# The front of a macaron layer reordered: x before the weights, norms on two engines, constant matmuls, two pieces of the shared expert ahead of the tile loop

## The chip, the cores and the metric

One core of a Trainium2 chip runs the whole program. The metric is the device time of one execution in microseconds (us). The kernel before took 502.56 us in the median of 3 runs (502.23 to 504.35).

## What is computed

Three blocks follow one another on x (4 batches of 512 tokens, 256 features, float32), each as a residual on the layer-normed x: half a mixture-of-experts block, an attention block with 3 heads, half the same mixture again.

```python
x = x + 0.5 * ffn(layernorm(x))
x = x + attn(layernorm(x))
x = x + 0.5 * ffn(layernorm(x))

def ffn(x):                      # 16 experts, 2 per token, F = 128
    scores = sigmoid(x @ gate_w)
    selected = top_k(scores + expert_bias, 2)
    weights = scores at selected, divided by their sum
    shared = (silu(x @ shared_gate_w) * (x @ shared_up_w)) @ shared_down_w
    routed = sum over selected e of weights[e] * ((silu(g_e) * u_e) @ experts_down[e])
    return shared + routed
```

## The kernel before, in words

Each engine has its own hand-written program; the order of the work is the order in which those programs are written, and semaphores join them. Every product is made in three float32r matmuls (`three_pass`, L428): an operand is cut into a high part (a cast, on ScalarE) and a low part (a subtraction, on VectorE or GpSimd).

The part that the change touches is the first block up to the first tiles of its expert loop.

- **Loads** (`sp_program`, L2330 to L2347): SyncE issues x of batch 0, two packs of weights, x of batches 1 to 3, then more packs. There are 17 packs (the shared expert is pack 0), in six staging buffers that are used again once a pack has been split. ScalarE casts the high part of every pack (L938); VectorE splits the low part of packs 0, 1, 2, 14, 15, 16 (L1276), GpSimd that of the others (L2019).
- **Front**: VectorE takes the statistics of a batch (`front_stats`, L1316), GpSimd makes shift and rstd (`front_rstd`), ScalarE writes the normed rows (`front_norm`, L962), TensorE turns two rows of tiles at a time (`front_turn`, L477, 8 of them: 4 transposes each), ScalarE and VectorE split the result (`front_hi`, `front_lo`), and TensorE forms the router logits of a batch (`front_router`) and turns the sigmoids back (`turn_scores`).
- **Routing**: VectorE picks the two experts for tokens of batches 0 and 1, then of 2 and 3 (`choose`, from L1391); TensorE counts them (`rank_tokens`, L561); VectorE works out slots (`list_tiles`, L1553 to L1595), a one-hot of tiles (`pick_tile`, L1601) and of lanes (`pick_lanes`, L1608, four chunks); ScalarE multiplies the tile one-hot by the token number (16 activations, L989); TensorE sums them into the gather list (`index_tokens`); VectorE copies it out (`indexed`, L1620). Only then can GpSimd gather rows of normed tokens (`load`, L2145).
- **Shared expert**: batches 0 and 1 are done in the front (`shared_gu`, `shared_y`); batches 2 and 3 in four pieces of 256 tokens (`piece_gu`, `piece_y`) between steps of the tile loop.
- **Tile loop** (`ffn`, L687 on TensorE): 47 tiles of 128 gathered token rows. A step s turns the rows of tile s (L438), makes gate and up of tile s-1, turns the product of tile s-3 (L718) and makes the output of tile s-4. Between steps come the pieces, the folds of attention weights (`fold`) and late splits.

SyncE, ScalarE, VectorE and GpSimd take their lists strictly in turn; on TensorE too a matmul that waits holds those behind it.

## Time and profile before

| what | before |
|---|---|
| median of 3 runs | 502.56 us |
| the profiled execution | 501.38 us |
| its span, first to last instruction | 500.1 us |
| TensorE matmul busy | 439.3 us (88%) |
| VectorE busy | 341.6 us (68%) |
| ScalarE busy | 270.1 us (54%) |
| GpSimd busy | 277.0 us (55%) |
| mean granted TensorE clock | 0.961 of 2.4 GHz |

The span is the stretch that the trace covers; the profiled execution's own time is 1.3 us above it. Times in the rows below are counted from the span's start. A matmul's line is that of the helper that issues it, so a group is told apart by its operands: `xn_all` are normed rows, `gate_sp` the router, `x_front` and `xT` turned normed rows, `raw` gathered rows, `v_sp` the shared expert's product.

### The profile page before, as it was taken

To read this page: it belongs to the slowest core of one execution; us is meant where nothing else is said; L and a number is where in the kernel's file an instruction comes from. 1 tells how busy PE (TensorE), PEld (TensorE's weight loads), DVE (VectorE), ACT (ScalarE), POOL (GpSimd) and SP (SyncE) were. 2 spreads that over 40 slices of the span, in tenths; PEclk is the share of its full clock that TensorE was granted. 3 is DMA by queue.
4 is the path that set the end of the run, shared out by engine and by line. 5 is a ranking of instruction groups with operands and counts; after the bars stand their busy time and mean duration, and the time that the engine had idled before them with its cause. 6 is when DMAs were issued, how large, how long until landed. Compare 5 with 4: busy or idle time off the path is not lost. (4 is left out here: it accounts for less than half of the span.)

```text
span 500.1 us, 10186 instructions
## 1 busy us (share of the span) xinstructions
PE 439.3 (88%) x2963; PEld 392.6 (78%) x2963; DVE 341.6 (68%) x1068; ACT 270.1 (54%) x728; POOL 277.0 (55%) x322
## 2 busy tenths in 40 slices
PE   1676799998889999999999999989979879999982
PEld 1345699998877889978888888978868677899962
DVE  5579676565774765367557775675685788777778
ACT  4886356665666545445444454535435654677750
POOL 5383855446753853475425746748657167366660
PEclk9987599999999999999999999999998989999995
DMA  8662256554662200021000201104001556466967
GB/s 293 251 216 83 82 180 208 183 169 145 190 155 72 76 2 1 2 63 33 24 10 22 65 22 54 58 1 145 30 23 68 161 193 224 150 196 194 306 220 252
DMA packets 44468, 60.33 MB, mean 121 GB/s; under 512 B 6080, under 2 KB 36800, under 8 KB 44416
## 3 DMA queue, kind: packets, MB, share of 16 engines
q1 hardware_dynamic: 34688, 37.11, 23.2%
q0 software_dynamic: 7584, 20.98, 13.5%
q10 hardware_dynamic: 2144, 1.60, 1.0%
q8 instruction: 27, 0.44, 0.4%
q14 instruction: 25, 0.20, 0.2%
HBM read 34.75 MB, written 24.91 MB: 119 GB/s over the span
## 5 line engine op out<-in xcount | busy, mean ns | idle before, releaser
L2185 POOL TENSOR_TENSOR e_sp<-raw,e_sp 128x512 fp32r<-128x512 f32 x48 | 62.3, 1298 | 64.7 <-ACT e_sp L1215 63.9
L432 PE MATMUL bank<-v_sp,e_sp 128*128 128x256 f32 x576 | 77.7, 285 | 2.4 <-DVE x_sb L1771 2.0
L432 PEld LDWEIGHTS bank<-v_sp,e_sp 128*128 128x128 f32 x576 | 75.0, 192 | 6.2 <-issue 2.8
L432 PE MATMUL bank<-g_sp,xT 128*128 128x512 f32 x288 | 75.9, 399 | 0.3 <-DVE g_sp L1757 0.3
L1236 ACT ACTIVATE raw<-bank,softmax_row 128x512 f32<-128x512 f32 x48 | 33.2, 692 | 54.9 <-DVE softmax_row L1934 54.5
L2145 POOL DMA_INDIRECT raw<-xn_dram,gather_at x47 | 45.6, 970 | 31.1 <-PE bank L438 24.9
L2110 POOL DMA_INDIRECT pair_dram<-raw,slot_i x47 | 46.0, 980 | 26.7 <-ACT raw L1101 23.4
L432 PEld LDWEIGHTS bank<-g_sp,xT 128*128 128x128 f32 x288 | 52.2, 191 | 9.9 <-DVE g_sp L1757 0.7
L432 PE MATMUL bank<-w_hi,e_sp 128*128 x188 | 51.4, 297 | 0.8 <-DVE e_sp L1740 0.8
L1934 DVE TENSOR_REDUCE softmax_row<-bank 128x1 f32<-128x512 f32 x48 | 32.9, 686 | 25.0 <-PE bank L432 24.5
L1740 DVE TENSOR_TENSOR e_sp<-bank,e_sp 128x128 fp32r<-128x128 f32 x94 | 27.2, 289 | 33.1 <-ACT e_sp L1071 33.0
L432 PE MATMUL bank<-w_hi,xt_late 128*128 x188 | 46.1, 308 | 1.9 <-DVE xt_late L1744 1.2
L1950 DVE SCALAR_TENSOR_TENSOR v_sp<-bank,softmax_row,v_sp 128x256 fp32r<-128x256 f32 x48 | 23.2, 484 | 35.1 <-ACT v_sp L1246 35.1
L432 PE MATMUL bank<-b_sp,xT 128*128 128x256 f32 x288 | 44.2, 289 | 3.1 <-DVE v_sp L1950 2.8
L432 PE MATMUL bank<-w_hi,xT 128*128 x188 | 45.9, 307 | 0.7 <-DVE xT L1744 0.6
L432 PEld LDWEIGHTS bank<-b_sp,xT 128*128 128x128 f32 x288 | 37.9, 190 | 5.5 <-DVE v_sp L1950 4.9
L1089 ACT ACTIVATE raw<-bank 128x128 f32<-128x128 f32 x94 | 26.2, 279 | 25.0 <-PE bank L432 24.8
L432 PEld LDWEIGHTS bank<-w_hi,e_sp 128*128 128x128 f32 x188 | 35.8, 191 | 3.3 <-issue 2.0
L1071 ACT CAST e_sp<-bank 128x128 fp32r<-128x128 f32 x94 | 25.4, 270 | 21.0 <-PE bank L718 20.8
L432 PE MATMUL bank<-xT,a_sp 128*128 128x512 f32 x144 | 35.6, 394 | 0.5 <-DVE xT L1695 0.5
L432 PEld LDWEIGHTS bank<-w_hi,xt_late 128*128 128x128 f32 x188 | 33.0, 193 | 3.3 <-issue 2.9
L1750 DVE TENSOR_TENSOR raw<-raw,bank 128x128 f32<-128x128 f32 x94 | 27.0, 287 | 12.0 <-ACT raw L1089 8.2
(310 smaller groups left out, 1103.4 us busy)
## 6 DMA issues: line engine op xcount, KB each, us to landing
stage<-slab_dram SPq DMA_DIRECT2D x47, 136.0 KB
y_dram<-stage SPq DMA_DIRECT2D x47, 128.0 KB, 2.5
late_pair<-pair_dram SPq DMA_DIRECT2D x16, 256.0 KB, 4.4
slab_dram<-stage SPq DMA_DIRECT2D x17, 136.0 KB
stage<-in_w_pack SPq DMA_DIRECT2D x6, 384.0 KB, 5.1
stage_more<-in_w_pack SPq DMA_DIRECT2D x6, 384.0 KB, 3.5
x_sb<-in_x SPq DMA_DIRECT2D x4, 512.0 KB, 7.4
xn_dram<-xn_all SPq DMA_DIRECT2D x4, 512.0 KB, 5.0
```

Source lines behind the costliest of these rows:

```text
L432: m = pe.matmul(dst, lhs[k][l], rhs[k][r], start=(first and k == 0 and i == 0), stop=(last and k == n - 1 and i == 2), skip_group_check=True)
L1071: act.copy(ht_rows[:, v % 2, 0], bank[HT_BANK][:, 0:P]).then_inc(s_hT_hi, 1)
L1089: act.activation(h_buf[:, g % 2, :], bank[GU_BANKS[g % 2]][:, 0:F], ACT.Silu).then_inc(s_silu, 1)
L1236: act.activation(e32[:, i, :], bank[S_BANKS[i]][:], ACT.Exp, bias=row_max[:, i, :], accum_out=row_sum[:, i, :]).then_inc(s_exp, 1)
L1740: dve.tensor_tensor(ht_rows[:, v % 2, 1], bank[HT_BANK][:, 0:P], ht_rows[:, v % 2, 0].bitcast(F32), ALU.subtract).then_inc(s_hT_lo, 1)
L1750: dve.tensor_tensor(h_buf[:, g % 2, :], h_buf[:, g % 2, :], bank[GU_BANKS[g % 2]][:, F:GU], ALU.mult).then_inc(s_act, 1)
L1934: dve.tensor_reduce(row_max[:, i, :], bank[S_BANKS[i]][:], AX, ALU.max, negate=True).then_inc(s_max, 1)
L1950: dve.scalar_tensor_tensor(out=v_sp[:, i, 1, :], in0=bank[V_BANK][:, 0:H], scalar=row_inv[:, i, :], in1=v_sp[:, i, 0, :].bitcast(F32), op0 ...
L2110: pool.indirect_dma_start(pair_dram, bass.IndirectOffsetOnAxis(ap=tile_id[:, j % (TOPK * NT):j % (TOPK * NT) + 1].bitcast(U32), axis=0), y ...
L2145: pool.indirect_dma_start(row_buf[0][:, n % ROWS, :], None, xn_dram, bass.IndirectOffsetOnAxis(ap=gather_at[:, n:n + 1], axis=0)).then_inc ...
L2185: pool.tensor_tensor(e_sp[:, i, 1, :], e32[:, i, :], e_sp[:, i, 0, :].bitcast(F32), ALU.subtract).then_inc(s_e_lo, 1)
```

## The change

1. **Loads.** x of batches 0 and 1 are issued first, then pack 0, then x of batches 2 and 3, then packs 1 to 6.
2. **Statistics and norms.** VectorE takes the statistics of all four batches before it splits pack 1. ScalarE norms batches 0 to 2, in twos between the high parts; VectorE norms batch 3 (`last_norm`, four rows), and GpSimd makes no shift for it.
3. **Constant matmuls.** `keep_busy` issues 36 float16 matmuls of 512 columns on constants: 24 before the first turn, 12 between turns. They write a PSUM bank that is free then.
4. **TensorE's order in the routing.** `shared_gu(0, 0)` moves ahead of the second `rank_tokens`, and two pieces move ahead of the first tile: `piece_gu(0)` ahead of `index_tokens`, `piece_gu(1)` behind `shared_y(0, 0)`. Their second halves stay in the loop, at steps 3 and 6 in place of 6 and 13.
5. **VectorE's order in the routing.** The token number is multiplied into the tile one-hot by one VectorE instruction in place of the 16 on ScalarE. `shared_mul(0, 1)` moves behind `indexed`. The routing weights are begun ahead of the loop and ended after its first low part.
6. **Splits.** GpSimd splits pack 12 ahead of the first gather; only pack 13 stays between gathers 2 and 3.
7. **Loop steps.** Pieces 2 and 3 come at steps 16 and 24 in place of 17 and 24, folds at 8, 13, 22, 29, 33 in place of 8, 15, 22, 29, 32.

```diff
-    FOLD_STEPS = (8, 15, 22, 29, 32)
+    FOLD_STEPS = (8, 13, 22, 29, 33)
-    PIECE_STEPS = (3, 10, 17, 24)
+    PIECE_GUS = {16: 2, 24: 3}
+    PIECE_SILUS = {1: 0, 4: 1, 17: 2, 25: 3}
+    PIECE_TURNS = {2: 0, 5: 1, 18: 2, 26: 3}
+    PIECE_YS = {3: 0, 6: 1, 19: 2, 27: 3}
+    PIECE_SINKS = {4: 0, 7: 1, 20: 2, 28: 3}
...
+            def keep_busy(n):
+                for _ in range(n):
+                    pe.matmul(bank[FRONT_BANK][:], ones[:], before[:].unsqueeze(1).to_broadcast([P, BANK // P, P]),
+                              start=True, stop=True, skip_group_check=True)
...
             pe.wait_ge(s_const, 1)
+            keep_busy(24)
             front_turn(0)
+            keep_busy(2)
             front_turn(1)
+            keep_busy(4)
             for b in range(1, B):
                 front_turn(2 * b)
+                keep_busy(2)
                 front_turn(2 * b + 1)
                 front_router(0, b - 1)
...
             rank_tokens(0, False)
+            pe.wait_ge(s_pair_lo, FRONT_PAIRS)
+            shared_gu(0, 0)
             rank_tokens(0, True)
-            shared_gu(0, 0)
             shared_gu(0, 1)
             pack_experts()
+            piece_gu(0)
             index_tokens(0)
             shared_y(0, 0)
+            piece_gu(1)
...
             split_weight(0)
+            front_norm(0, 0, 4)
+            front_hi(0, 0)
+            front_norm(1, 0, 2)
+            front_hi(0, 1)
+            front_norm(1, 2, 4)
+            front_hi(0, 2)
+            front_norm(2, 0, 2)
+            front_hi(0, 3)
+            front_norm(2, 2, 4)
             split_weight(1)
-            front_norm(0)
-            front_norm(1)
-            front_hi(0, 0)
-            front_hi(0, 1)
-            front_norm(2)
...
+            def last_norm(i):
+                dve.wait_ge(s_front_pow, B)
+                for t in range(ACT_ROWS + i, ACT_ROWS + i + 2):
+                    norm_rows(xn_all[:, t, :], t).then_inc(s_last_norm, 1)
...
-                dve.tensor_tensor(pick_tile[:], tile_row.unsqueeze(1).unsqueeze(1).to_broadcast(shape),
-                                  tile_sb[:].rearrange("p k t -> p t k").unsqueeze(3).to_broadcast(shape),
-                                  ALU.is_equal).then_inc(s_picked, 1)
+                flat = pick_tile[:].rearrange("p t k n -> p t (k n)")
+                chained(dve.tensor_tensor(pick_tile[:], tile_row.unsqueeze(1).unsqueeze(1).to_broadcast(shape),
+                                          tile_sb[:].rearrange("p k t -> p t k").unsqueeze(3).to_broadcast(shape),
+                                          ALU.is_equal))
+                dve.tensor_tensor(flat, flat, token_no[:].unsqueeze(2).to_broadcast([P, NT, TOPK * TILE_COLS]),
+                                  ALU.mult).then_inc(s_token, 1)
...
             pick_lanes(3)
-            shared_mul(0, 1)
             shared_lo(0, 0)
             indexed(0)
-            run(routing_weights(0, 0, NT))
+            first_weights = routing_weights(0, 0, NT)
+            next(first_weights)
+            shared_mul(0, 1)
             shared_sink(0, 0)
             shared_lo(0, 1)
...
                 if n == 0:
                     pool.wait_ge(s_xn_out, 16 * B)
-                    pool.wait_ge(s_wlo_pool, splits_by(LAST_SPLIT - 2, False))
+                    pool.wait_ge(s_wlo_pool, splits_by(LAST_SPLIT - 1, False))
...
             load_x(0)
+            load_x(1)
             load_weight(0)
-            load_weight(1)
-            for b in range(1, B):
-                load_x(b)
-            for n in range(2, STAGES):
+            load_x(2)
+            load_x(3)
+            for n in range(1, STAGES):
                 load_weight(n)
```

TensorE around the second count, before (`choice` are the picked experts, `w_hi` and `w_lo` with `x_front` the shared expert's gate and up for batch 0, `columns` the packing of experts):

```order
L567 MATMUL bank<-half_tile,ones 128x32
L571 MATMUL bank<-choice,ones 128x128
...
L571 MATMUL bank<-choice,ones 128x16
L432 MATMUL bank<-x_front,w_hi 128x512 x2
L432 MATMUL bank<-x_front,w_lo 128x512
...
L595 MATMUL bank<-ident,columns 1x48
L616 MATMUL bank<-pick_tile,pick_lane 128x48 x32
L432 MATMUL bank<-w_hi,v_sp 128x256
```

and after (lines are shifted; the rows with `xT` of 256 columns are piece 0):

```order
L588 MATMUL bank<-choice,ones 128x144
L440 MATMUL bank<-x_front,w_hi 128x512 x2
L440 MATMUL bank<-x_front,w_lo 128x512
...
L584 MATMUL bank<-half_tile,ones 128x32
L588 MATMUL bank<-choice,ones 128x128
...
L612 MATMUL bank<-ident,columns 1x48
L440 MATMUL bank<-xT,w_hi 128x256 x2
L440 MATMUL bank<-xT,w_lo 128x256
...
L633 MATMUL bank<-pick_tile,pick_lane 128x48 x32
L440 MATMUL bank<-w_hi,v_sp 128x256
```

The twelve matmuls of batch 0's gate and up now stand between the two counts, so the second count waits for them, and twelve of piece 0 stand ahead of the gather list.

VectorE from the tile one-hot to the gather list, before (`top_at` is the list of experts, `v_sp` the low part of the shared product):

```order
L1601 TENSOR_TENSOR pick_tile<-tile_at,tile_sb 128x1536
L1608 TENSOR_TENSOR pick_lane<-bank,lane 128x1024
L1616 TENSOR_SCALAR top_at<-bank 1x48
L1608 TENSOR_TENSOR pick_lane<-bank,lane 128x1024
L1336 TENSOR_TENSOR bank<-bank,xn 128x512
L1608 TENSOR_TENSOR pick_lane<-bank,lane 128x1024 x2
L1336 TENSOR_TENSOR bank<-bank,raw 128x512
L1340 TENSOR_TENSOR v_sp<-bank,v_sp 128x512
L1620 CAST gather_at<-bank 128x48
```

and after:

```order
L1635 TENSOR_TENSOR pick_tile<-tile_at,tile_sb 128x1536
L1638 TENSOR_TENSOR pick_tile<-pick_tile,token_no 128x1536
L1644 TENSOR_TENSOR pick_lane<-bank,lane 128x1024
L1652 TENSOR_SCALAR top_at<-bank 1x48
L1644 TENSOR_TENSOR pick_lane<-bank,lane 128x1024
L1366 TENSOR_TENSOR bank<-bank,xn 128x512
L1644 TENSOR_TENSOR pick_lane<-bank,lane 128x1024 x2
L1370 TENSOR_TENSOR v_sp<-bank,v_sp 128x512
L1656 CAST gather_at<-bank 128x48
```

One instruction of 1536 elements came in ahead of the lanes, and one of 512 (with `raw`) left the stretch.

VectorE in the loop's first steps, after (`xT` the low parts of gathered rows, `weight` the routing weights, `x_sb` the shared expert's sink, `w_lo` a late pack, the row with `raw` of 256 elements piece 0):

```order
L1786 TENSOR_TENSOR xT<-bank,xT 128x256
L1672 TENSOR_REDUCE weight<-route 128x32
...
L1680 SCALAR_TENSOR_TENSOR weight<-weight,total_w 128x16 x2
L1786 TENSOR_TENSOR xT<-bank,xT 128x256
L1792 TENSOR_TENSOR raw<-raw,bank 128x128
L1382 SCALAR_TENSOR_TENSOR x_sb<-bank,x_sb 128x512 x2
L1301 TENSOR_TENSOR w_lo<-stage,w_hi 128x768
L1388 TENSOR_TENSOR bank<-bank,raw 128x256
L1786 TENSOR_TENSOR xT<-bank,xT 128x256
```

Before, the weights stood ahead of the first of these rows and the piece's multiply came three steps later.

## Rows read from the trace of the kernel before

**Rows 1.** Busy time by stretch: us, PE, PEld, DVE, ACT, POOL, clock, DMA share, GB/s.

```profile
75.00:87.50 12.50, 12.50 (x105) 12.25 (x104) 8.06 (x24) 8.43 (x30) 6.24 (x7) 1.00 0.68 208
```

**Rows 2.** Timeline of ScalarE, first 28 us: start, duration, engine, line, operation.

```profile
9.76 2.07 ACT L962 ACTIVATE xn_all<-x_sb,shift,rstd 128x256 f32<-128x256 f32 x4 [1.67 <-POOL shift L2041]
...
26.47 1.07 ACT L968 CAST g_sp<-bank 128x512 fp32r<-128x512 f32 x2
27.43 0.85 ACT L938 CAST w_hi<-stage_more 128x768 fp32r<-128x768 f32 x1
```

**Rows 3.** Timeline of VectorE, 8 to 50 us.

```profile
8.76 1.41 DVE L1280 BATCH_NORM_STATS2 stats<-x_sb 128x6 f32<-128x256 f32 x4 [0.48 <-DMA x_sb<-in_x]
...
28.64 0.29 DVE L1391 TENSOR_TENSOR route<-bank,bias_sb 128x128 f32<-128x128 f32 x1 [0.26 <-PE bank L518]
...
36.05 0.20 DVE L1553 TENSOR_SCALAR bank<-bank 128x32 f32<-128x32 f32 x1 [0.62 <-PE bank L571]
...
40.96 1.75 DVE L1601 TENSOR_TENSOR pick_tile<-tile_at,tile_sb 128x1536 f16<-128x1536 f16 x1
...
49.52 0.18 DVE L1620 CAST gather_at<-bank 128x48 uint32<-128x48 f32 x1
49.64 1.07 DVE L1624 CAST slot_i<-slot 128x32 int32<-128x32 f32 x1
```

**Rows 4.** Timeline of TensorE, 10 to 42 us.

```profile
10.99 2.01 PE L484 MATMUL bank<-ident,xn_all 128*128 128x128 f32 x8 [10.99 <-ACT xn_all L962]
...
19.48 2.91 PE L432 MATMUL bank<-x_front,gate_sp 128*16 128x512 f32 x6
22.19 1.91 PE L484 MATMUL bank<-ident,xn_all 128*128 128x128 f32 x8
...
25.78 1.09 PE L484 MATMUL bank<-ident,xn_all 128*128 128x128 f32 x8
...
35.79 1.20 PE L432 MATMUL bank<-x_front,w_hi 128*128 128x512 f32 x2
...
41.06 0.64 PE L432 MATMUL bank<-xT,w_hi 128*128 128x512 f32 x2
```

**Rows 5.** Timeline of GpSimd, 2 to 53 us.

```profile
2.75 0.29 POOL L2012 TENSOR_SCALAR_AFFINE_SELECT before<-before 128x128 f16<-128x128 f16 x1
...
39.04 1.84 POOL L2019 TENSOR_TENSOR w_lo<-stage_more,w_hi 128x768 fp32r<-128x768 f32 x1
48.85 1.82 POOL L2019 TENSOR_TENSOR w_lo<-stage_more,w_hi 128x768 fp32r<-128x768 f32 x1 [7.97 <-ACT w_hi L938]
51.55 1.22 POOL L2145 DMA_INDIRECT raw<-xn_dram,gather_at  x1 [0.87 <-POOL w_lo L2019]
```

**Rows 6.** Timeline of TensorE, 49 to 73 us.

```profile
49.65 0.58 PE L432 MATMUL bank<-w_hi,v_sp 128*128 128x256 f32 x1 [0.69 <-DVE v_sp L1340]
...
54.56 0.69 PE L438 MATMUL bank<-ident,raw 128*128 128x128 f32 x2 [1.98 <-DMA raw<-xn_dram,gather_at]
...
62.20 0.27 PE L718 MATMUL bank<-ident,raw 128*128 128x128 f32 x1
...
63.26 0.38 PE L432 MATMUL bank<-w_hi,xT 128*128 x1 [0.57 <-DVE xT L1744]
...
72.22 0.27 PE L718 MATMUL bank<-ident,raw 128*128 128x128 f32 x1
```

**Rows 7.** Timeline of VectorE, 51 to 63 us.

```profile
51.34 0.69 DVE L1630 TENSOR_REDUCE weight<-route 128x32 f32<-128x512 f32 x1
...
52.94 1.28 DVE L1352 SCALAR_TENSOR_TENSOR x_sb<-bank,x_sb 128x512 f32<-128x512 f32 x2
...
55.69 0.42 DVE L1744 TENSOR_TENSOR xT<-bank,xT 128x256 fp32r<-128x256 f32 x1
...
61.84 0.95 DVE L1276 TENSOR_TENSOR w_lo<-stage,w_hi 128x768 fp32r<-128x768 f32 x1
62.70 0.42 DVE L1744 TENSOR_TENSOR xT<-bank,xT 128x256 fp32r<-128x256 f32 x1
```

More of the change, by code:

```diff
@@ L520, in turn_scores, with shared_gu @@
                 m.then_inc(s_score_t, 1)
-            def shared_gu(r, b):
+            def shared_gu(r, b, halves=(0, 1)):
                 c = r * B + b
@@ L540, in shared_gu @@
                     pe.wait_ge(s_xt_lo, DONE[1])
-                for half, done in ((0, s_sg), (1, s_su)):
+                for half in halves:
+                    done = (s_sg, s_su)[half]
                     if c == B and half == 1:
@@ L1867, in dve_program @@
             dve.tensor_tensor(gate_sp[:, 1], gate_raw[:], gate_sp[:, 0].bitcast(F32), ALU.subtract).then_inc(s_gate_lo, 1)
-            split_weight(1)
-            front_stats(2)
-            front_lo(0, 0)
-            front_stats(3)
-            for n in range(1, 4):
-                front_lo(0, n)
+            split_weight(0)
+            front_stats(2)
+            front_stats(3)
+            front_lo(0, 0)
+            front_lo(0, 1)
+            front_lo(0, 2)
+            last_norm(0)
+            front_lo(0, 3)
+            last_norm(2)
+            split_weight(1)
+            front_lo(0, 4)
+            front_lo(0, 5)
             split_weight(2)
-            for n in range(4, FRONT_PAIRS):
-                front_lo(0, n)
+            front_lo(0, 6)
+            front_lo(0, 7)
             run(choose(0, 0, SPLIT_AT))
@@ L1898, in between1 @@
             def between1(s):
+                if s == 0:
+                    run(first_weights)
                 if s == 1:
@@ L2169, in pool_program @@
             for n in range(NW):
-                if n not in DVE_SPLITS and n < LAST_SPLIT - 1:
+                if n not in DVE_SPLITS and n < LAST_SPLIT:
                     split_weight(n)
```

138 lines of the change are left out of this document (78 added, 60 removed).

## The prediction, made before the changed kernel was run

> **What bounds the kernel now.** I read the busy time by stretch first, then the timelines of the engines over the first 75 us, and followed who waits for whom. In the tile loop TensorE is busy in 12.50 of 12.50 us [rows 1], so what is taken out of TensorE's list there, or brings the loop forward, comes off the end; nothing behind the loop is timed by a clock of its own. Ahead of the loop one chain sets the pace: ScalarE's first norms at 9.76 and its last cast at 26.47, ending 27.54 [rows 2]; VectorE's first choice at 28.64, its slots from 36.05, the tile one-hot at 40.96 and the gather list at 49.52 [rows 3]; GpSimd's first gather at 51.55 [rows 5]; TensorE's first tile at 54.56 and the product turned in step 3 at 62.20 [rows 6]. The reader is to see TensorE's two speeds beside it: eight transposes take 2.01 and later 1.09 us, and two matmuls of 512 columns 1.20 at 35.79 and 0.64 at 41.06 [rows 4]. The first of each is the 1.2 GHz level, the second 2.4 GHz. The chain's end, from 49.65, runs at half again: 0.58 us for 256 columns [rows 6].
>
> **The change, part by part.** All times are counted in the profiled execution.
>
> *Loads.* The second batch's statistics waited 0.48 us for x [rows 3]; with x of batch 1 second in the queue that goes. Pack 0 comes later, but ScalarE sat idle for 1.67 us ahead of its first norm [rows 2], which covers it. The first norm hangs on x of batch 0, first in both orders: it stays at 9.76.
>
> *Constants.* The last constant is written at 3.04 (2.75 + 0.29) [rows 5]. Twelve matmuls of 512 columns take 5.27 us at half clock (35.79 to 41.06) [rows 4], 0.44 each, so 0.22 at full. The clock had risen by the end of those 5.27 us of unbroken work. If 24 fillers do the same, 12 run at half and 12 at full: 5.3 + 2.6, to 11.0, where the first turn stood before (10.99) [rows 4]. Cost 0. Bounds: 8.3 if all ran at full, no loss; 13.6 if none did, a loss of 2.6.
>
> *Norms.* ScalarE's list from the first norm to the last cast is then 12 norms (2.07 for four: 6.2), 8 casts (1.07 for two: 4.3), two pack casts (0.85 each: 1.7) and one sigmoid, of a cast's size (0.55): 12.7, to 22.5. Waits for the turns add about a microsecond, since TensorE turns batch 3 behind the scores of batch 0: 23.5. VectorE's four norms and the pack splits lie in its waits for these casts. The first choice then waits for TensorE, where the router of batch 2 (2.91 at half [rows 4], 1.5 at full) and the scores of batch 1 stand behind the turns: 24.8 in place of 28.64, 3.8 earlier.
>
> Here the clock matters. In the rows, TensorE rose to full between the turn at 22.19 (1.91 us for eight) and that at 25.78 (1.09) [rows 4], after a stretch that began with the router at 19.48 and ended with transposes alone. The Trainium skill (TensorE: Matmul & The Clock Gate, Part 4: PE-mode transpose) says that a transpose does not count as busy in the way of other matmuls. By that rule the turns would do nothing for the clock in the front, and the last rival below would be the forecast; the trace speaks against it.
>
> *Gate and up between the counts.* Two choices and the second count took 36.05 - 28.64 = 7.4 us [rows 3]: 3.3 for a choice, 0.8 for a count. The twelve matmuls now ahead of the second count take 2.6 at full clock. They begin after the first count (24.8 + 3.3 + 0.8 = 28.9) and end at 31.5; the second choice is ready at 31.4. Cost 0.1; at half clock (5.3) it would be 2.8. TensorE is busy almost without a break from 11 on, so I take full: slots from 32.4 in place of 36.05.
>
> *The token multiply.* The slots' work is unchanged (36.05 to 40.96, 4.9): one-hot at 37.3. The added multiply has its size, 1.75 [rows 3], some 1.7 in a row of instructions. It replaces ScalarE's 16 activations, which were not last in the chain. The question is the port between VectorE and GpSimd. The cast of 32 elements at 49.64 took 1.07 us and ended at 50.71, just behind GpSimd's split (48.85 + 1.82 = 50.67) [rows 3, 5]: it sat out the split. Before, the one-hot began at 40.96, 0.08 behind GpSimd's last split (39.04 + 1.84) [rows 5]: it met nobody. Now the one-hot comes 3.7 earlier, while GpSimd, fed by ScalarE's casts from about 24.9 on, has eight splits of 1.8 in a row, to 39.5. I charge the end of one split to the one-hot (0.4) and one whole split to the multiply, since the two follow one another and GpSimd's next split stands waiting at the gap: 1.7 + 0.4 + 1.8 = 3.9. Bounds: 1.7 (no wait) and 5.3 (two whole splits). The Trainium skill (SBUF — State Buffer, SBUF: two separate sides) has this as an exclusive lock, for VectorE instructions with two SBUF inputs against a GpSimd instruction that reads SBUF; both new neighbours are of that kind. By it the sum stands; without it the first rival does.
>
> *Gather list.* From the one-hot to the list took 8.56 [rows 3]; one multiply of 512 elements leaves it (0.6). List: 37.3 + 3.9 + 8.56 - 0.6 = 49.1 in place of 49.52. GpSimd's pack 12, now split ahead of the first gather, is done before that by the same count (about 47.4), its load being issued when the split of pack 10 frees the buffer.
>
> *The first tile.* TensorE starts batch 0's down product at 49.25 in place of 49.65: twelve matmuls of 256 columns, 2.6 at half. Piece 1 behind it costs the same, to 54.5. Row 0 is there by 53.3: the gather goes out by 50.3, and took 3.0 to the turn (51.55 to 54.56) [rows 5, 6]. So the first tile stays at 54.5. But the clock, by the same 5.3 us, comes up there; before, the loop began at half (0.69 us for the two transposes at 54.56 [rows 6]).
>
> *First steps of the loop.* Here VectorE is late next. Its first low part moves from 55.69 to 55.4. From it to the third there now stand two low parts (0.4 each), the weights (51.34 to 52.94: 1.6), a multiply of half that size (0.3), two sinks (1.28), a pack (0.95) and the piece's multiply (0.42) [rows 7]: 5.4, to 60.8 in place of 62.70. TensorE's gate and up of tile 2 follow at 61.4 in place of 63.26 [rows 6]. To step 8's turn it took 8.96 (to 72.22) [rows 6], with piece 0 in it: 1.3 for its first half (half of the 2.6) and 0.65 for its second. Now it holds two second halves and no first, and I add 0.3 for VectorE, which carries two late packs, two pieces and a sink in these steps: 8.96 - 1.3 + 0.65 + 0.3 = 8.6, to 70.0. Lead 2.2.
>
> *Rest of the loop.* Piece 1's halves are gone from steps 10 and 13: 1.95. Folds and pieces moved by a step or two have their data long before; GpSimd's one split between gathers in place of two is slack. Cost 0.
>
> Sum: 2.2 + 1.95 = 4.2 us. The profiled execution would go from 501.4 to 497.2; the median of the runs lies 1.2 above it, so against 502.56 I forecast **498.4**.
>
> **The rivals.** *No wait at the port.* GpSimd is through with its splits or yields: the list comes 2.2 earlier, all behind it too: 496.2. For it: the multiply needs only one gap between splits; against it, the cast at 49.64.
>
> *Half clock for the gate and up of batch 0.* TensorE has gaps of about a microsecond while VectorE chooses. If the clock falls there, the second count is 2.7 later: 501.1.
>
> *VectorE swallows the lead in the first steps.* If its seven steps cost 2.2 more, only the two pieces' share in the later loop is left: 500.6.
>
> *Slower: the fillers without the clock.* If the clock stays at half, fillers are plain work on an engine in the chain: 24 end at 13.6, then eight turns (1.0 each), twelve fillers (5.3), three routers (2.9) and two score turns (0.4): the first choice at 36.4, 11.6 later than forecast: 510.0. It decides once TensorE holds the first choice back by more than the 4.2 of gain; one round of turns and a router at half costs some 3. Against it: both long unbroken stretches in these rows ended at full.
>
> **How the numbers follow.** Forecast 0.46, no wait at the port 0.24, half clock at the gate and up 0.12, VectorE 0.10, fillers without the clock 0.08. A measurement of this kernel can tell about 0.5%, 2.5 us, from no change. Faster by more takes nearly all of the first two, and a third of the third and fourth, whose bounds reach 2 us to either side: 0.76. Slower takes most of the last: 0.07. Within: 0.17. The range reaches from the port rival with a 2 us better clock (494.5) to the half-clock rival with a late one (502.0).
>
> **What would show it.** First choice near 24.8, with the turns at 1.1 us for eight. The gate and up of batch 0 at 0.64 for two. One-hot or multiply longer than 1.75, beside GpSimd's splits. List near 49, first tile near 54.5, third low part near 61. If the list comes before 47, the port was free; if the first choice comes after 28.6, the fillers failed. A time above 502 makes the forecast wrong, one below 494.5 its sizes.

## The result, and the profile after

The changed kernel took 494.83 us in the median of 4 runs (493.32 to 495.61), against 502.69 us for the kernel before in the same session: ratio 0.9834, 95% interval 0.9802 to 0.9867, so 7.9 us less where 4.2 us less was forecast. Measured once more as the control of the experiments (run 5) it was 0.9862 (0.9843 to 0.9881), 7 us less. The profiled execution took 495.61 us, the slowest of the first four, with a span of 494.4 us: 5.7 us less than before, since the kernel before was profiled in an execution 1.2 us below its median.

The timeline of the changed kernel follows, engine by engine (ScalarE, VectorE, TensorE, GpSimd), in the columns of the rows shown ahead of the prediction.

```profile
9.63 2.08 ACT L991 ACTIVATE xn_all<-x_sb,shift,rstd 128x256 f32<-128x256 f32 x4 [1.08 <-POOL shift L2094]
...
21.69 0.59 ACT L997 CAST g_sp<-bank 128x512 fp32r<-128x512 f32 x1 [0.28 <-PE bank L500]
...
23.42 0.29 DVE L1424 TENSOR_TENSOR route<-bank,bias_sb 128x128 f32<-128x128 f32 x1 [0.42 <-PE bank L534]
...
30.86 0.20 DVE L1586 TENSOR_SCALAR bank<-bank 128x32 f32<-128x32 f32 x1 [0.64 <-PE bank L588]
...
35.77 1.98 DVE L1635 TENSOR_TENSOR pick_tile<-tile_at,tile_sb 128x1536 f16<-128x1536 f16 x1
37.78 3.27 DVE L1638 TENSOR_TENSOR pick_tile<-pick_tile,token_no 128x1536 f16<-128x1536 f16 x1
...
46.87 0.21 DVE L1656 CAST gather_at<-bank 128x48 uint32<-128x48 f32 x1
...
53.24 0.42 DVE L1786 TENSOR_TENSOR xT<-bank,xT 128x256 fp32r<-128x256 f32 x1 [1.98 <-ACT xT L1102]
...
58.23 0.41 DVE L1786 TENSOR_TENSOR xT<-bank,xT 128x256 fp32r<-128x256 f32 x1
...
3.10 7.88 PE L487 MATMUL bank<-before,ones 128*128 128x512 f16 x24 [3.10 <-POOL before L2062]
10.82 0.62 PE L500 MATMUL bank<-ident,xn_all 128*128 128x128 f32 x4
...
15.11 1.63 PE L440 MATMUL bank<-x_front,gate_sp 128*16 128x512 f32 x6
...
27.40 0.71 PE L440 MATMUL bank<-x_front,w_hi 128*128 128x512 f32 x2
...
46.92 0.58 PE L440 MATMUL bank<-w_hi,v_sp 128*128 128x256 f32 x1
...
49.66 0.63 PE L440 MATMUL bank<-xT,w_hi 128*128 128x256 f32 x2
...
52.22 0.80 PE L446 MATMUL bank<-ident,raw 128*128 128x128 f32 x4
...
57.26 0.30 PE L739 MATMUL bank<-ident,raw 128*128 128x128 f32 x1
...
58.78 0.38 PE L440 MATMUL bank<-w_hi,xT 128*128 x1 [1.00 <-DVE xT L1786]
...
67.30 0.27 PE L739 MATMUL bank<-ident,raw 128*128 128x128 f32 x1
...
25.36 3.62 POOL L2069 TENSOR_TENSOR w_lo<-stage_more,w_hi 128x768 fp32r<-128x768 f32 x2
...
36.09 6.62 POOL L2069 TENSOR_TENSOR w_lo<-stage_more,w_hi 128x768 fp32r<-128x768 f32 x2
...
47.98 1.22 POOL L2198 DMA_INDIRECT raw<-xn_dram,gather_at  x1 [2.88 <-DVE gather_at L1656]
```

The reader is to see, from the top: ScalarE's first norm stands where it stood (9.76 in [rows 2]), but its last high part ends at 22.28 in place of 27.54. VectorE's first choice comes at 23.42 in place of 28.64 [rows 3], 5.2 earlier. The lead halves on the way to the gather list (46.87 in place of 49.52), since one-hot and multiply take 5.2 us where one one-hot took 1.75: GpSimd's two splits beside them take 6.62 where two took 3.62. Then the lead grows again: the turn of step 8 comes at 67.30 in place of 72.22 [rows 6], 4.9 earlier.

Busy time by stretch of the changed kernel, in the columns of rows 1:

```profile
42.50:52.50 10.00, 7.41 (x58) 6.89 (x57) 7.92 (x12) 3.36 (x5) 5.89 (x6) 0.50 0.28 81
...
75.00:87.50 12.50, 12.50 (x98) 11.83 (x97) 6.64 (x21) 7.85 (x28) 5.84 (x7) 1.00 0.60 181
```

In the tile loop TensorE is busy in all of 12.50 us, as in [rows 1]. From 42.5 to 52.5, around the list and behind it, it runs at the 1.2 GHz level (0.50).

From step 8 on I follow the lead by the product's turn in the two traces. It is 4.9 at step 8 and 6.7 at step 21, once pieces 0 and 1 are past; at the last turn it is 5.8. In this execution the clock stood at half from 134.5 to 138.0 us (0.51 in that stretch) while TensorE was full of work, just behind a wait of 1.9 us for a gathered row; in run 1, which has no such fall, the lead of 7.6 at step 21 is 7.8 at the last turn. In the control (run 5), which has no fall there either, 6.9 becomes 6.5. So behind step 21 the lead moves by less than one microsecond from execution to execution: a fall of the clock is one cause, and what makes the rest stays open.

### The profile page after: what moved, and what is told of

Its sections match the earlier page's. It is cut to its first block and busy times, and to the rows that moved or that the text cites. A ratio compares the mean times of both kernels' runs of the same rounds, so it can differ in the third digit from the quotient of the medians.

```text
span 494.4 us, 10246 instructions
## 1 busy us (share of the span) xinstructions
PE 444.4 (90%) x2999; PEld 393.1 (80%) x2999; DVE 344.6 (70%) x1073; ACT 263.4 (53%) x708; POOL 278.8 (56%) x320
## 5 line engine op out<-in xcount | busy, mean ns | idle before, releaser
L440 PE MATMUL bank<-g_sp,xT 128*128 128x512 f32 x288 | 74.8, 395 | 0.3 <-DVE g_sp L1799 0.3
L2000 DVE SCALAR_TENSOR_TENSOR v_sp<-bank,softmax_row,v_sp 128x256 fp32r<-128x256 f32 x48 | 23.2, 484 | 35.1 <-ACT v_sp L1271 35.1
L440 PEld LDWEIGHTS bank<-w_hi,xT 128*128 128x128 f32 x188 | 33.0, 193 | 2.8 <-issue 2.6
```

The lines of the kernel that those rows point to most:

```text
L440: m = pe.matmul(dst, lhs[k][l], rhs[k][r], start=(first and k == 0 and i == 0), stop=(last and k == n - 1 and i == 2), skip_group_check=True)
L2000: dve.scalar_tensor_tensor(out=v_sp[:, i, 1, :], in0=bank[V_BANK][:, 0:H], scalar=row_inv[:, i, :], in1=v_sp[:, i, 0, :].bitcast(F32), op0 ...
```

## The experiments

Eighteen runs, each timed against the kernel before on the same chip. The three times are from the profiled execution of each: first choice, gather list and the turn of step 8.

| run | what | ratio (95% interval) | choice | list | step 8 |
|---|---|---|---|---|---|
| | before | 1 | 28.64 | 49.52 | 72.22 |
| | the change | 0.9834 (0.9802 to 0.9867) | 23.42 | 46.87 | 67.30 |
| 1 | no constant matmuls | 0.9879 (0.9861 to 0.9897) | 23.23 | 46.72 | 66.51 |
| 2 | token number in PSUM | 0.9839 (0.9820 to 0.9857) | 23.13 | 45.05 | 64.60 |
| 3 | pieces 0, 1 in the loop | 0.9936 (0.9921 to 0.9950) | 23.09 | 46.52 | 68.03 |
| 4 | gate and up behind the count | 0.9864 (0.9846 to 0.9881) | 23.16 | 46.59 | 66.28 |
| 5 | the change again | 0.9862 (0.9843 to 0.9881) | 23.28 | 46.75 | 67.20 |
| 6 | all norms on ScalarE | 0.9935 (0.9911 to 0.9958) | 26.63 | 50.47 | 70.33 |
| 7 | as 2, pack 14 later | 0.9820 (0.9800 to 0.9840) | 23.57 | 46.01 | 65.56 |
| 8 | as 2, constants ahead of the list | 0.9885 (0.9858 to 0.9912) | 23.19 | 45.07 | 65.94 |
| 9 | the front of before | 0.9971 (0.9949 to 0.9992) | 28.55 | 51.88 | 72.27 |
| 10 | before, with the constants | 1.0002 (0.9985 to 1.0019) | 28.22 | 48.83 | 71.83 |
| 11 | multiply on ScalarE | 0.9820 (0.9801 to 0.9840) | 23.46 | 43.63 | 64.62 |
| 12 | as 11, with 4 and 7 | 0.9847 (0.9817 to 0.9877) | 23.23 | 44.48 | 67.29 |
| 13 | norms batch by batch | 0.9864 (0.9840 to 0.9888) | 24.66 | 48.11 | 67.61 |
| 14 | loads as before | 0.9899 (0.9874 to 0.9925) | 26.66 | 50.09 | 69.64 |
| 15 | as 11, first gather early | 0.9844 (0.9817 to 0.9872) | 23.01 | 46.76 | 69.44 |
| 16 | as 2, one-hot's operand too | 0.9815 (0.9788 to 0.9843) | 23.68 | 45.41 | 65.27 |
| 17 | as 11, one-hot's operand in PSUM | 0.9826 (0.9803 to 0.9849) | 23.65 | 43.55 | 64.65 |
| 18 | as 17, first gather early | 0.9823 (0.9798 to 0.9848) | 23.41 | 43.34 | 66.43 |

**Run 1. Without the constant matmuls.**

```diff
-            keep_busy(24)
             front_turn(0)
-            keep_busy(2)
             front_turn(1)
-            keep_busy(4)
...
                 front_turn(2 * b)
-                keep_busy(2)
```

> The changed kernel without its 36 constant matmuls. Theory A (they carry the clock in the front): TensorE turns at 1.2 GHz from 10.8 us on, about 1.0 us for four transposes and 2.9 for a router instead of 0.65 and 1.63, and becomes the engine that paces the front; the first choice comes at 26 to 27 us instead of 23.42, the gather list 2.5 to 3.5 later, the time is about 497.8 us (497 to 499). Rival B (the real work of the front raises the clock by itself, or ScalarE paces the front whatever the clock): first choice within 0.6 us of 23.42, time 494 to 495.5.

Timeline of run 1, VectorE's first choice and TensorE's front:

```profile
23.23 0.29 DVE L1420 TENSOR_TENSOR route<-bank,bias_sb 128x128 f32<-128x128 f32 x1 [0.25 <-PE bank L534]
...
10.51 2.01 PE L500 MATMUL bank<-ident,xn_all 128*128 128x128 f32 x8 [10.51 <-ACT xn_all L987]
...
15.50 2.34 PE L440 MATMUL bank<-x_front,gate_sp 128*16 128x512 f32 x6
17.67 1.03 PE L500 MATMUL bank<-ident,xn_all 128*128 128x128 f32 x8
```

Rival B holds. By their durations the first turns run at half (2.01 us for eight), the clock comes up inside the first router (2.34, between 2.91 at half and 1.63 at full), and the choice is where the control has it. The durations have to be read here: the clock column of the profile shows 1.00 in this stretch too, and its first change in the kernel before comes only behind 33 us. The intervals of run 1 and the control overlap; at most some 0.5% hangs on the 36 matmuls. The Trainium skill (TensorE: Matmul & The Clock Gate, Part 4: PE-mode transpose), against which the prediction set the trace, says that a transpose does not count as busy like other matmuls. Here the clock rose only once a router ran, which agrees with it; the rise is too close behind the turns to decide it, and no run has turns alone. So "the trace speaks against it" was more than the prediction's rows showed, where a router stood ahead of the turns as well. Nor would that rule have made the prediction's last rival its forecast, since the constant matmuls are no transposes.

**Run 10. The kernel before, with the constant matmuls only** (the lines of run 1, added).

> The kernel before with the 36 constant matmuls and nothing else. Theory A (in the kernel before, too, ScalarE's list paces the front): first choice 28.0 to 28.7 us, time within 0.7 us of the kernel before. Rival B (its turns at 1.2 GHz held the casts back): the turns take 0.65 us for four, the first choice comes 1.0 to 2.5 us earlier, time 1 to 2.5 us below.

```profile
28.22 0.29 DVE L1400 TENSOR_TENSOR route<-bank,bias_sb 128x128 f32<-128x128 f32 x1 [0.42 <-PE bank L523]
...
10.24 0.66 PE L489 MATMUL bank<-ident,xn_all 128*128 128x128 f32 x4 [0.36 <-ACT xn_all L971]
...
16.51 1.09 PE L489 MATMUL bank<-ident,xn_all 128*128 128x128 f32 x4 [3.77 <-DVE x_front L1337]
```

In this timeline of VectorE and TensorE the first turn is fast (0.66 for four), but behind a wait of 3.77 us for VectorE's low part the next is at half again (1.09). From 19.4 on TensorE is faster than before (its first router takes 1.76 where it took 2.91), and yet first norm to first choice takes 19.1 us (9.09 to 28.22) where it took 18.9. Theory A: no time. A faster TensorE was not what the front lacked.

**Run 9. The front of before, all behind it changed.** Loads, statistics, norms and the two lists up to the last pair are those of before; no constants.

```diff
             split_weight(0)
+            split_weight(1)
             front_norm(0, 0, 4)
+            front_norm(1, 0, 4)
             front_hi(0, 0)
-            front_norm(1, 0, 2)
             front_hi(0, 1)
-            front_norm(1, 2, 4)
+            front_norm(2, 0, 4)
...
```

> The changed kernel with the front of the kernel before: loads, statistics, norms all on ScalarE, the order of ScalarE's and VectorE's lists up to the last pair of batch 3, and no constant matmuls; all that stands behind the first choice stays changed. Theory A (the lead of the first choice goes through the chain one to one): first choice at 28.3 us, step 8's turn 5 us later than the control's 67.2, time about 499.4 us (498.5 to 500.3), so that the front is some two thirds of the gain and what stands behind it 1.5 to 2.5 us. Rival B (the later front meets fewer of GpSimd's splits at the token multiply and less idle time on TensorE, and so gets back 1.5 to 2.5 us of it): time 497 to 498.3.

VectorE's timeline in run 9:

```profile
40.93 3.33 DVE L1630 TENSOR_TENSOR pick_tile<-tile_at,tile_sb 128x1536 f16<-128x1536 f16 x1
44.30 1.76 DVE L1633 TENSOR_TENSOR pick_tile<-pick_tile,token_no 128x1536 f16<-128x1536 f16 x1
...
51.88 0.21 DVE L1651 CAST gather_at<-bank 128x48 uint32<-128x48 f32 x1
```

Theory A. Against the control the choice is 5.3 us later, step 8 is 5.1 later and the time 0.0109 of some 501.5 us, 5.5 us, longer. So the front makes about 5.5 of the control's 7 us. What stands behind it is worth 1.5 us: with the choice at 28.55 the list comes at 51.88 (before: 49.52), yet step 8 at 72.27 (before: 72.22). So the changes of the routing take 2.4 us and give it back by step 8. At step 21 the lead over before is 1.9 us (96.75 against 98.69), once the loop is past the steps from which piece 1 is gone; which of the changes behind the front gave what, beyond that, no run separates.

**Runs 6, 13 and 14. Which edit of the front?** Run 6 puts batch 3's norms back on ScalarE, run 13 the norms ahead of the high parts batch by batch, run 14 x of batch 1 behind packs 0 and 1.

```diff
-    ACT_ROWS = (B - 1) * TB
+    ACT_ROWS = B * TB
...
+            front_norm(3, 0, 2)
             split_weight(1)
             front_hi(0, 4)
+            front_norm(3, 2, 4)
```

> The changed kernel with the four norms of batch 3 back on ScalarE (GpSimd makes their shift again). Theory A (ScalarE's list paces the front, as the run without constant matmuls says): the list grows by four norms of 0.52 us, 2.1 us, of which the 0.4 to 0.7 us of its waits may absorb a part; the first choice comes 1.4 to 2.1 us later than in the control, and the time is 1.4 to 2.5 us above it. Rival B (VectorE or TensorE paces the front): first choice within 0.4 us, time within 0.6 us of the control.

TensorE's second and third router and VectorE's first choice in run 6:

```profile
17.77 1.63 PE L440 MATMUL bank<-xT,gate_sp 128*16 128x512 f32 x6
...
23.14 2.91 PE L440 MATMUL bank<-xT,gate_sp 128*16 128x512 f32 x6
...
26.63 0.29 DVE L1426 TENSOR_TENSOR route<-bank,bias_sb 128x128 f32<-128x128 f32 x1 [1.79 <-PE bank L534]
```

Theory A in kind, but 3.35 us and not 1.4 to 2.1: the longer list leaves TensorE waiting (2.07 us ahead of the score turn at 21.47), the clock falls, and the third router runs at half (2.91 in place of 1.63). The median is 0.0073, 3.7 us, above the control's. But the twelve times reach from 495.6 to 500.6, and the profiled execution, 500.06, is one of the long ones; four lie between 495.6 and 497.0, where the control has 494.3, and no trace shows what the clock did in them.

```diff
             front_norm(0, 0, 4)
+            front_norm(1, 0, 4)
             front_hi(0, 0)
-            front_norm(1, 0, 2)
             front_hi(0, 1)
-            front_norm(1, 2, 4)
+            front_norm(2, 0, 4)
...
```

> The changed kernel with ScalarE's norms of batches 0 to 2 ahead of its high parts batch by batch, as in the kernel before (norms 0, norms 1, two high parts, norms 2, two high parts); VectorE keeps batch 3. The list is as long as before. Theory A (the interleaving is part of the lead, since TensorE and VectorE get their first operands earlier): the first low part comes 2.1 us later, ScalarE then waits for turns; first choice 1.5 to 3 us later than the control's 23.3, time 1.5 to 3 us above it. Rival B (only the length of ScalarE's list counts): first choice within 0.6 us, time within 0.7 us of the control.

The choice is 1.4 us later, just short of theory A; the time is the control's, as rival B had it. The list was 1.4 later too, but list to first tile took 4.5 us (48.11 to 52.61) where the control took 5.35: TensorE reached full clock at 51.5, while it still had three quarters of piece 1 ahead of the first tile. Neither theory had that.

```diff
             load_x(0)
-            load_x(1)
             load_weight(0)
-            load_x(2)
-            load_x(3)
-            for n in range(1, STAGES):
+            load_weight(1)
+            for b in range(1, B):
+                load_x(b)
+            for n in range(2, STAGES):
```

> The changed kernel with the loads in the order of before: x of batch 1 behind packs 0 and 1. Theory A (ScalarE paces the front and its first norm hangs on batch 0 alone): VectorE waits some 1 to 2 us for batch 1, the norms of batch 1 may start up to 1 us later; first choice 0 to 1 us later, time 0 to 1 us above the control. Rival B (the order of the loads is what let the norms be interleaved): first choice over 1.5 us later and time 1.5 us or more above.

VectorE's statistics of batch 1 and its first choice in run 14:

```profile
9.53 1.41 DVE L1305 BATCH_NORM_STATS2 stats<-x_sb 128x6 f32<-128x256 f32 x4 [3.22 <-DMA x_sb<-in_x]
...
26.66 0.29 DVE L1424 TENSOR_TENSOR route<-bank,bias_sb 128x128 f32<-128x128 f32 x1 [0.43 <-PE bank L534]
```

Rival B. The statistics wait 3.22 us for x (0.48 in [rows 3]), since the split that stood ahead of them is gone; the choice is 3.4 later, the time 0.0037, 1.9 us, longer. The three edits do not add: 3.35, 1.4 and 3.4 are 8.1, and all of the front is 5.3. Undoing one makes the others wait.

**Run 5. The control.**

> The changed kernel once more, unedited, as the control beside the experiments. Its first ratio to the kernel before was 0.9834 (0.9802 to 0.9867); expected between 0.981 and 0.987, with the first choice at 23.1 to 23.5 us and step 8's turn at 67.0 to 67.5.

As expected: ratio 0.9862, first choice 23.28, step 8 at 67.20.

**Runs 2 and 16. The port.** Run 2 multiplies by a copy of the token numbers in PSUM, run 16 takes the one-hot's row of tile numbers from PSUM as well. The work stays the same.

```diff
+            chained(dve.tensor_copy(token_nos, token_no[:]))
...
-                dve.tensor_tensor(flat, flat, token_no[:].unsqueeze(2).to_broadcast([P, NT, TOPK * TILE_COLS]),
+                dve.tensor_tensor(flat, flat, token_nos.unsqueeze(2).to_broadcast([P, NT, TOPK * TILE_COLS]),
```

> The changed kernel with the token numbers copied once to PSUM at the start, so that the multiply of the tile one-hot has one SBUF operand instead of two. Theory A (the multiply waits for a GpSimd split at the shared port): the multiply takes 1.75 us instead of 3.27, GpSimd's pair of splits beside it 3.6 to 5.3 instead of 6.62, the gather list comes at about 45.3 instead of 46.87, the first tile's turn at about 50.7 instead of 52.22, time 493.3 (492.8 to 494). Rival B (the multiply is that slow by its own form): it stays above 3 us and the time within 0.4 of 494.8. Rival C (the list comes earlier but the loop's first steps are bound elsewhere): list at 45.3, time within 0.4 of 494.8.

> Token numbers and the row of tile numbers both copied to PSUM at the start, so that neither the tile one-hot nor the multiply on VectorE has two SBUF operands. Theory A (both waits are GpSimd's splits): one-hot 1.75 us, multiply 1.75, GpSimd's pair beside them 3.6 in place of 6.62; list at 44.7 to 45.0, time 1.5 to 2.2 us below the control (ratio 0.9862), and as low as the run with the multiply alone or 0.2 lower. Rival B (the one-hot's length has another cause): one-hot stays at 1.95 or more.

VectorE's multiply and list, GpSimd's pair of splits and TensorE's turn of step 3 in run 2:

```profile
37.48 1.75 DVE L1639 TENSOR_TENSOR pick_tile<-pick_tile,bank 128x1536 f16<-128x1536 f16 x1
...
45.05 0.21 DVE L1657 CAST gather_at<-bank 128x48 uint32<-128x48 f32 x1
...
35.78 5.08 POOL L2071 TENSOR_TENSOR w_lo<-stage_more,w_hi 128x768 fp32r<-128x768 f32 x2
...
54.56 0.30 PE L740 MATMUL bank<-ident,raw 128*128 128x128 f32 x1
```

One-hot, multiply and the pair of splits in run 16:

```profile
36.05 1.75 DVE L1637 TENSOR_TENSOR pick_tile<-bank,tile_sb 128x1536 f16<-128x1536 f32 x1
37.82 1.75 DVE L1640 TENSOR_TENSOR pick_tile<-pick_tile,bank 128x1536 f16<-128x1536 f16 x1
...
36.36 3.60 POOL L2073 TENSOR_TENSOR w_lo<-stage_more,w_hi 128x768 fp32r<-128x768 f32 x2
```

Theory A in both. With one operand in PSUM the multiply takes 1.75 in place of 3.27 and GpSimd's pair 5.08 in place of 6.62; with both operations freed it takes 3.60, its usual time. The Trainium skill (SBUF — State Buffer, SBUF: two separate sides) calls it an exclusive lock, held for a whole instruction, of a VectorE instruction with two SBUF inputs against a GpSimd instruction that reads SBUF; the trace agrees. Step 8 is 2.6 us earlier in run 2 than in the control, 1.7 from the list; the rest goes with the clock, which stands at half until 48.0 in place of 52.6. So the wait at the port is shown by the durations; in time, run 2's interval (0.9820 to 0.9857) still overlaps the control's, and run 16's just touches it.

**Runs 11, 17, 15 and 18. The multiply on ScalarE.** Its 16 activations come back, in ScalarE's wait for a DMA; run 17 also takes the one-hot's operand from PSUM; runs 15 and 18 add to runs 11 and 17 a first gather ahead of the split of pack 12.

```diff
-            for n in LOADED[12:-1]:
+            for n in LOADED[12:14]:
                 split_weight(n)
+            scale_tokens(0, NT)
             shared_hi(0, 0)
+            for n in LOADED[14:-1]:
+                split_weight(n)
...
+                    if n == 1:
+                        split_weight(LAST_SPLIT - 1)
                     if n == FIRST_ROWS:
```

> The changed kernel with the token multiply back on ScalarE: 16 activations, put behind its casts of packs 14 and 15 and ahead of batch 0's high part and pack 12, where ScalarE waited 4.75 us for a DMA. Theory A (VectorE's list is the bound from the slots to the gather list): the list comes 3.2 us earlier than in the control, at 43.3 to 43.7; time 2 to 3.3 us below the control, and below the run with the operand in PSUM (0.9839 of the kernel before). Rival B (the activations are last in the chain themselves, or delay pack 12's cast and with it GpSimd's split ahead of the first gather): list at 43.5 but the first tile no earlier than 49.4, or list after 44.5; time no lower than the run with the operand in PSUM.

GpSimd's timeline in run 11:

```profile
43.47 1.82 POOL L2075 TENSOR_TENSOR w_lo<-stage_more,w_hi 128x768 fp32r<-128x768 f32 x1 [2.23 <-ACT w_hi L967]
46.16 1.22 POOL L2204 DMA_INDIRECT raw<-xn_dram,gather_at  x1 [0.87 <-POOL w_lo L2075]
```

Rival B: the list is there at 43.63, but the first gather stands behind the split of pack 12, and the first tile is hardly earlier than in run 2 (49.20 against 49.38).

> The token multiply on ScalarE as in the eleventh run, and GpSimd's first gather ahead of its split of pack 12 (the list stood ready 1.3 us before the gather was issued behind that split). Theory A: first gather at about 44.9 us instead of 46.16, first tile's turn at about 48.0 instead of 49.20; the second row is no earlier, so the time is 0.3 to 1 us below that run. Rival B (the second row and VectorE's list up to the third low part are the bound): time within 0.3 us of it.

VectorE's one-hot and GpSimd's pair of splits in run 15:

```profile
35.38 5.55 DVE L1643 TENSOR_TENSOR pick_tile<-tile_at,tile_sb 128x1536 f16<-128x1536 f16 x1
...
35.72 3.59 POOL L2075 TENSOR_TENSOR w_lo<-stage_more,w_hi 128x768 fp32r<-128x768 f32 x2
```

Neither theory. In this execution GpSimd's splits follow one another without a gap until 39.31, and the one-hot ends 1.62 behind them, where in the control it had its turn between two splits. Up to the first gather its program is run 11's, whose one-hot took 1.98 us, so the same program meets the port in more than one way. The profiled execution is the slowest of the run's times (497.55; four of the six lie between 493.4 and 494.4); whether the port makes the others differ, no trace shows.

> The token multiply on ScalarE as in the eleventh run, and the one-hot with its operand in PSUM. Theory A: one-hot 1.75 us whatever GpSimd does, list at 43.2 to 43.5, first tile still held to about 49.2 by GpSimd's split of pack 12 ahead of the first gather; time as in the eleventh run (ratio 0.982) within 0.5 us. Rival B (the 5.55 us of the one-hot in run 15 had another cause than the splits): one-hot of 2 us or more again in this run or the next.

> The run before with the first gather ahead of the split of pack 12. Theory A: first gather at 44.5 us, first tile's turn at about 47.9, time 0.3 to 1 us below the run before. Rival B (the second row and VectorE's list up to the third low part are the bound): time within 0.3 us of it.

Run 17: theory A, one-hot 1.75, list 43.55, first tile held to 49.14. Run 18: the first gather goes out at 44.45 and the first tile turns at 48.55, but the second row comes at 50.80 in place of 50.52, behind the split that now stands between the gathers. Between the two TensorE waits 1.87 us, and from 51.8 to 55.2 its clock stands at half, which it does not in run 17; step 8 is 1.8 later. In time, rival B.

**Run 3. The pieces back in the loop** (with their bank, their waits and the steps of the folds as before).

```diff
-            piece_gu(0)
             index_tokens(0)
             shared_y(0, 0)
-            piece_gu(1)
...
-    PIECE_GUS = {16: 2, 24: 3}
+    PIECE_GUS = {3: 0, 10: 1, 17: 2, 24: 3}
```

> The changed kernel with pieces 0 and 1 back between steps 3 to 6 and 10 to 13 of the tile loop, with the steps of the folds and later pieces as before. Theory A (a piece's twelve matmuls cost the loop what they take at full clock, and ahead of the loop only piece 1 stood in the chain): the loop gets 2 x 1.45 us more, the first tile turns 1.2 us earlier (when its row lands, about 51.0), so time about 496.5 (496 to 497.3). Rival B (the pieces also keep TensorE busy where the clock would stay low longer): the clock rises later by about 3 us of half-speed work, time 497.5 to 499. Rival C (the pieces were hidden in waits of the loop's first steps): time within 0.5 of 494.8.

First and third low part in run 3 (VectorE) and its first tile's turn (TensorE):

```profile
51.77 0.42 DVE L1780 TENSOR_TENSOR xT<-bank,xT 128x256 fp32r<-128x256 f32 x1 [0.85 <-ACT xT L1096]
...
58.53 0.41 DVE L1780 TENSOR_TENSOR xT<-bank,xT 128x256 fp32r<-128x256 f32 x1
...
50.63 0.69 PE L446 MATMUL bank<-ident,raw 128*128 128x128 f32 x2 [1.12 <-DMA raw<-xn_dram,gather_at]
```

Rival B: the first tile is earlier, but at half (0.69 for two turns), and the clock stays there until 57.1. By the third low part the gain is gone; the lead over before is 4.2 at step 8 and 4.4 at step 21, where the control has 5.0 and 6.9. In time the pieces are worth 0.0074, 3.7 us. From step 8 to step 21 the lead grows by 1.9 in the control and by 0.2 here.

**Run 4. Gate and up of batch 0 behind the second count** (the two calls exchanged).

> The changed kernel with batch 0's gate and up back behind the second count. Theory A (the place decides only when the second count runs): the slots start at about 30.5 instead of 30.86, the list 0.3 to 0.4 earlier, time 494.4 (494.0 to 494.8). Rival B (it fills TensorE's wait for the second choice and so keeps the clock up, and moves 2.7 us of work out of the wait for the list): the gates and ups run later, at half clock for a part, piece 0 ends after 42 us and holds the first index matmul back by 1 to 3 us; time 495.8 to 497.5.

The slots start at 30.31 in place of 30.74 in the control. The gate and up then run at half for three of four groups (1.05 us for two matmuls at 31.25), but TensorE is done by 39.2, ahead of the lanes. The list is only 0.16 earlier. Step 8 is 0.9 earlier in this execution, whose clock was at full when the first tile came, but the time is the control's: in time, the place is worth nothing that shows.

**Runs 7, 8 and 12. Three tries that gave little.** Run 7 is run 2 with pack 14's split in step 2 (`LATE_SPLITS = {2: 14, 3: 15, 5: 16}`). Run 8 is run 2 with 20 constant matmuls in TensorE's waits for the list. Run 12 is run 11 with the edits of runs 4 and 7.

> The token multiply with its operand in PSUM, as before, and VectorE's split of pack 14 moved from step 1 of the tile loop to step 2, behind the third low part. Theory A (VectorE's list from the first to the third low part paces the loop's first steps, with TensorE waiting 0.9 us at the third): the third low part 0.9 us earlier than 55.53, gate and up of tile 2 at about 55.2 instead of 56.08, time 0.7 to 1.0 us below the run with the multiply alone. Rival B (what the split delays then, piece 0's low part and the low part of step 3, costs as much): time within 0.3 us of it.

First to third low part took 4.06 us (51.56 to 55.62) where run 2 took 5.33. But this execution was 1 us behind run 2 at the list: 0.4 since the choice, 0.5 from VectorE's wait for batch 0's high part, which ScalarE made behind a late pack. Step 8 came 1 us later than in run 2, and the intervals of the two ratios overlap: inconclusive.

> The token multiply with its operand in PSUM, and 20 constant matmuls on TensorE in its waits for the gather list (12 ahead of the first index matmul, 2, 4 and 2 between the chunks). Theory A (constant work in an idle stretch keeps the clock at 2.4 GHz, so that batch 0's down product and piece 1 behind the list run in 2.7 us instead of 4.2): TensorE is at the first tile when its row lands, about 0.5 us earlier than 49.4, and the loop starts at full clock; time 0.3 to 0.8 us below the run with the multiply alone. Rival B (the list itself is the bound, or the constants delay the index matmuls): time within 0.3 us of it or up to 1 us above.

Busy time by stretch of run 8:

```profile
45.00:48.20 3.20, 2.99 (x24) 2.93 (x24) 3.20 (x8) 1.20 (x2) 1.72 (x2) 1.00 0.05 13
48.20:51.80 3.60, 1.55 (x10) 0.95 (x9) 1.81 (x4) 1.25 (x4) 3.21 (x3) 1.00 0.32 105
51.80:55.20 3.40, 3.40 (x19) 3.40 (x17) 2.06 (x8) 0.28 (x1) 2.58 (x3) 0.50 0.19 52
```

The clock stays up to the list and through the work behind it, as theory A wanted. TensorE is then early and waits for rows (1.55 of 3.60 us busy), and the clock falls just as the loop is full of work. The fall was moved, not avoided, and step 8 comes 1.3 later than in run 2. The median is above run 2's by 0.0046, 2.3 us, more than either theory had; as the profiled execution is the shortest of the six, its trace does not show all of that.

> The last kernel with batch 0's gate and up behind the second count, and VectorE's split of pack 14 in step 2 of the loop. Theory A (each is a wait on VectorE in the chain): another 0.3 to 0.4 us at the slots and 0.4 to 0.9 us at the third low part, so 0.7 to 1.3 us below the run without them. Rival B (TensorE's clock, low longer since it has more gaps, takes it back): within 0.4 us of it.

Rival B, and more: the clock was at half from 28.3 to 35.1 and twice again before 55.6, and step 8 came at 67.29 in place of run 11's 64.62. This execution is a long one of the six (492.2 to 496.9), and the interval overlaps run 11's.

Runs 2, 7, 11, 16, 17 and 18 all stand between 0.9815 and 0.984; run 16 and the control just touch with their intervals. Their times do not tell them apart. Of the kernels tried I would keep run 16's: it is 9 us faster than before, about 2 us below the control, and its one-hot and multiply wait for no split.

## Why the direction was right and the size wrong

The lead at step 8 was forecast at 2.2 us and is 4.9. Stretch by stretch:

| stretch | forecast | measured | missed |
|---|---|---|---|
| first choice | 24.8 | 23.42 | 1.4 |
| choice to slots | 7.6 | 7.44 | 0.2 |
| slots to one-hot | 4.9 | 4.91 | 0 |
| one-hot to list | 11.8 | 11.10 | 0.7 |
| list to first low part | 6.3 | 6.37 | -0.1 |
| first to third low part | 5.4 | 4.99 | 0.4 |
| third low part to step 8 | 9.2 | 9.07 | 0.1 |
| step 8 | 70.0 | 67.30 | 2.7 |

- **First choice, the term that was mis-sized most.** "Waits for the turns add about a microsecond" was added to a list of 12.7 us, 13.7 in all. From first norm to last cast took 12.65 (9.63 to 22.28): 0.38 and 0.28 of waits, and 12.0 for the list itself. The list was added up from durations that overlap in a row: a cast takes 0.57, and the next instruction starts 0.46 behind its start. Last cast to first choice took 1.1 and not 1.3. The same part put the loads at the 0.48 us that showed in the trace before. Run 14 has them at 3.4: the wait had been small because a split stood ahead of it. The forecast's end point held that gain, its term for the loads did not.
- **Constants.** They end at 10.98 (11.0 forecast), cost nothing, and by run 1 brought at most some 0.5%. The last rival, in which the clock stays at half under them, fell: the first turns behind them took 0.62 for four. Nor was the clock a condition of the gain: without them it comes up by itself at about 17, and run 10 shows that the front before did not wait for it. Run 6 shows where the clock does enter: when ScalarE is slow, TensorE idles, and a router at half adds 1.3.
- **Gate and up between the counts.** 0.71 for two matmuls, full clock; choice to slots is 7.44 against 7.41 before. Right, and the rival with half clock fell.
- **The token multiply.** The mechanism was right: the port, with one split waited for. From the one-hot to the first lane it took 5.20 us where it took 1.67 before, so the added price was 3.53 and not 3.9. The rest of the 0.7 is a wait of 0.37 us of VectorE for TensorE's packing of the experts, which stood in the stretch before and is gone. The rival "no wait at the port" fell by runs 2 and 16. But its sign was badly chosen: "if the list comes before 47, the port was free". The list came at 46.87 with the port taken, because the choice was early. And the price is not one number: in run 9 the one-hot waited for a split and the multiply for none, in run 15 the one-hot for two.
- **First tile.** At 52.22 behind piece 1 at half clock, as forecast from the list on.
- **First steps of the loop.** First to third low part was 0.4 shorter than worked out; the rival in which VectorE swallows the lead fell.
- **The loop.** The lead grows by 1.8 from step 8 to step 21 (1.95 forecast).

The sum of these is 4.9 + 1.8 = 6.7 in place of 4.2, against 7 and 7.9 in the two timings. Of the 2.5 us by which the sum was missed, the first choice makes 1.4. What stays open: how much of the 0.9 between the two timings is chance, what the later splits, the routing weights and the moved folds are worth one by one, and how the 3.7 us that run 3 gives to the pieces divide between their matmuls and the clock.

## What to carry to other kernels

A wait that shows as 0.48 us can hide 3 us of dependence: before a reordering, ask of each wait what stood ahead of it and covered it. Milestones test a sum; to test a step, read that step's own duration and that of its neighbour. Constant work on an idle TensorE raises the clock in the trace, but moves the end only if TensorE was the engine waited for; look for that first.

## What the runs showed of the hardware

- VectorE with two SBUF operands and GpSimd's split wait for one another instruction by instruction, and who gets the gap between two splits is not fixed: one-hot and multiply took 1.99 + 3.26 us in run 5, 3.33 + 1.76 in run 9, and the one-hot alone 5.55 in run 15. With one operand in PSUM each takes 1.75.
- A clock that is kept up in one wait can fall behind the next: in run 8 it held to 51.8 us and then stood at half for 3.4 us of full work, behind a stretch in which TensorE was busy for 1.55 of 3.60 us. In run 18, without those constants, it did the same at 51.8; in run 17, which differs in the order of a gather and a split, it did not.
- A late start can cost less than it is late: in run 13 the list came 1.4 us later than in the control and step 8 only 0.4, since the clock was up when the first tile came.
